# A top-k attention kernel: three of four mask passes on ScalarE, earlier flags, and the last batch set up in the first buffers

## What was changed

In the loop VectorE makes one mask of a group (k = 0) and ScalarE three (k = 1, 2, 3), now spread between its counts; the last three groups have all four masks on VectorE. `ND` holds this split. VectorE fetches the flags of group s-3 after the first selection instead of the second, and mask, evictions and selections stand in a new order. On TensorE the scores of tile 3 come after `exps` 6 to 11 and `values_of`. Batches 2 and 3 both use buffer set 0 (`SET`), the fourth one after the third, so that ring slot 2 comes free after batch 1; the selection of group 0 is moved in between the set-up of batch 3, and the loop begins at s = 3. The bias of the experts is split by GpSimd into three bf16 parts, multiplied by a bf16 copy of the choice in one pass, and added last instead of first.

```diff
+SET = (0, 1, 0, 0)
+USE = (1, 1, 2, 3)
+ND = [1] * (NG - 3) + [G] * 3
...
+        def masked(g, k):
+            if k < ND[g]:
+                return s_msk, sum(ND[:g]) + k + 1
+            return s_mska, sum(G - n for n in ND[:g]) + k - ND[g] + 1
...  # ScalarE, main loop
                 counts(s - 1, 0, 0)
+                if s == 3:
+                    key_second(3)
                 counts(s - 1, 0, 1)
                 if s >= 4:
                     copy_parts(s - 4, 1)
-                counts(s - 1, 1, 0)
-                counts(s - 1, 1, 1)
-                if s >= 3:
-                    exps(s - 3, 0, 3)
-                    masks(s - 3)
+                mask(s - 3, 1)
+                count(s - 1, 1, 0)
+                exps(s - 3, 0, 3)
+                count(s - 1, 1, 1)
+                count(s - 1, 1, 2)
+                exps(s - 3, 3, 6)
+                mask(s - 3, 2)
+                mask(s - 3, 3)
                 if s >= 4:
                     heads_out(s - 4, 1)
+                count(s - 1, 1, 3)
+                exps(s - 3, 6, 9)
                 counts(s - 1, 2, 0)
-                if s >= 3:
-                    exps(s - 3, 3, 6)
-                if s >= 3:
-                    exps(s - 3, 6, 9)
-                counts(s - 1, 2, 1)
-                if s >= 3:
-                    exps(s - 3, 9, 12)
-                    copy_parts(s - 3, 0)
-                    exps(s - 3, 12, 14)
-                    heads_out(s - 3, 0)
+                exps(s - 3, 9, 12)
+                count(s - 1, 2, 2)
+                exps(s - 3, 12, 14)
+                copy_parts(s - 3, 0)
+                count(s - 1, 2, 3)
+                heads_out(s - 3, 0)
...  # TensorE, main loop
-                if s >= 3:
-                    exps(s - 3, 6, 9)
+                exps(s - 3, 6, 12)
+                values_of(s - 3, 0)
                 scores(s, 3)
-                if s >= 3:
-                    exps(s - 3, 9, 12)
-                    values_of(s - 3, 0)
-                    add_parts(s - 3, 0)
-                    exps(s - 3, 12, 14)
+                exps(s - 3, 12, 14)
+                add_parts(s - 3, 0)
...  # VectorE, before the main loop (batch 3 with the selection of group 0)
+            select(0, 0)
+            candidates(0)
             x_statistics(3)
+            select(0, 1)
+            candidates(1)
             norm_x(3)
             copy_moments(3)
+            evict(2, 0)
...  # VectorE, main loop
-            for s in range(2, NG):
+            for s in range(3, NG):
+                select(s - 2, 0)
+                candidates(0)
+                fetch(s - 3)
+                select(s - 2, 2)
+                verify(s - 3)
+                cuts(s - 3)
+                mask(s - 3, 0)
                 evict(s, 0)
-                if s >= 2:
-                    candidates(2)
+                candidates(2)
+                select(s - 2, 1)
                 evict(s, 1)
-                if s >= 2:
-                    select(s - 2, 3)
-                    candidates(3)
+                candidates(1)
+                dve.drain()
+                select(s - 2, 3)
                 evict(s, 2)
-                if s >= 2:
-                    order(s - 2)
+                candidates(3)
+                order(s - 2)
                 evict(s, 3)
...  # TensorE, feed-forward: bias last, one bf16 product
-                    pe.matmul(ps_up(h, c), b1_at(c), oneT[h], start=(c % 2 == 0), stop=False)
+                    mm = pe.matmul(ps_up(h, c), b1_at(c), oneT_b[h], start=False, stop=(c % 2 == 1))
```

More of the change, by code:

```diff
@@ L181, in build @@
         gram = [r.take(D + 1) for r in sets]
-        xn, zq = xin, qres
+        xn, zq = xin, xnT
         cov = [a[:, 0:D] for a in gram]
         kbias = [sb(f"kbias{i}", [P, 1]) for i in range(2)]
-        kres = [arena[:, G * NK:G * NK + NK]] + [cT[b % 2] for b in range(1, B)]
+        kres = [arena[:, G * NK:G * NK + NK]] + [cT[SET[b]] for b in range(1, B)]
         used = [0]
@@ L213, in build @@
         rz, emx = each(QT * H), each(QT)
-        est, elog, eone = (tiles(each(QT * n)) for n in (6, NE, NE))
+        est, elog = (tiles(each(QT * n)) for n in (6, NE))
+        eone_all = carve(B * QT * 3 * 32 // 2, BF16)
+        eone = [eone_all[:, b * QT * 96:(b + 1) * QT * 96].rearrange("p (t n) -> p t n", t=QT) for b in range(B)]
         eag_all = carve(B * QT * 2).rearrange("p (b t s) -> p b t s", b=B, t=QT)
@@ L238, in w1_at @@
                     V_all[:, NE + e // 3, e % 3 * P:e % 3 * P + P])
+        b1_rows = V_all[:, KC - 2:KC, 0:NI // 2]
+        b1_parts = V_all[:, KC - 2:KC, NI // 2:NI // 2 + NI // 4].bitcast(BF16)
+        assert NI // 2 + NI // 4 <= (B - 1) * H * VD
+        KB = 64 + NE
         def b1_at(c):
[L242 to L248, removed]
+            return b1_parts[0:KB, c // 2, c % 2 * P:c % 2 * P + P]
+        oneT_b = [kst_flat[0:KB, b * T:b * T + T] for b in range(B)]
+        assert B * T <= 4 * NK
         s_const = sem("s_const")
@@ L318, in build @@
         s_epb = sem("s_epb")
+        s_ez = sem("s_ez")
+        s_b1 = sem("s_b1")
+        s_bi = sem("s_bi")
         s_hn = sem("s_hn")
@@ L447, in inputs, with input_columns @@
                 sp.dma_start(xin[i], x[b * L:b * L + L, :].rearrange("(t p) d -> p t d", p=P)).then_inc(s_px[i], 16)
[L448 to L451, removed]
+            def input_columns(b):
+                if b >= 2:
+                    sp.wait_ge(s_kp, b if b == 3 else b - 1)
+                    sp.wait_ge(s_vb, b if b == 3 else b - 1)
+                sp.dma_start(cT[SET[b]], ctxT[b * D:b * D + D, :]).then_inc(s_pct[SET[b]], 16)
             def query_rows(b):
@@ L465, in key_rows @@
                 for j in range(3):
-                    sp.dma_start(dst[:, j, :], kp[b % 2][j]).then_inc(s_pout[b % 2], 16)
-            inputs(0)
+                    sp.dma_start(dst[:, j, :], kp[SET[b]][j]).then_inc(s_pout[SET[b]], 16)
+            input_rows(0)
+            for dst, src in ((wk, WkT), (ident[:], ident_in)):
+                sp.dma_start(dst, src).then_inc(s_w, 16)
+            input_columns(0)
             for dst, src in ((wq, WqT), (wv, WvT), (bkc[:], column(bk)),
@@ L483, in _ @@
             stacked(1)
-            inputs(2)
+            input_rows(2)
+            input_columns(2)
+            stacked(2)
+            stacked(3)
+            query_rows(1)
+            key_rows(1)
+            input_rows(3)
+            stacked(4)
+            stacked(5)
+            query_rows(2)
+            key_rows(2)
+            input_columns(3)
+            stacked(6)
+            stacked(7)
+            highest(0)
+            query_rows(3)
+            key_rows(3)
+            highest(1)
             def first_layer():
@@ L493, in first_layer @@
                                  W1[e:e + n, :, 3 * P:].rearrange("e d n -> d e n")).then_inc(s_ew, 16)
-                sp.dma_start(V_all[0:NE, KC - 2, 0:3 * P], b1[:, 0:3 * P]).then_inc(s_ew, 16)
-                sp.dma_start(V_all[0:NE, KC - 1, 0:P], b1[:, 3 * P:]).then_inc(s_ew, 16)
-            for s in range(NG):
+                for r in range(0, 96, 32):
+                    sp.dma_start(b1_rows[r:r + NE, :, :], b1.rearrange("e (c n) -> e c n", c=2)).then_inc(s_ew, 16)
+            for s in range(3, NG):
                 if s + 1 < NG:
@@ L502, in _ @@
                     first_layer()
[L503 to L515, removed]
+                highest(s - 1)
+            sp.wait_ge(*masked(NG - 4, G - 1))
+            sp.wait_ge(*masked(NG - 3, G - 1))
             for b in range(B):
@@ L664, in shifted, with bias_parts @@
                                        vec.unsqueeze(1).broadcast_to([P, QT, D]), ALU.add).then_inc(s_ads, 1)
+            def bias_parts():
+                part = lambda r: (b1_parts[r:r + NE, :, :], b1_rows[r:r + NE, :, :])
+                pool.wait_ge(s_ew, 16 * 7)
+                pool.memset(b1_parts[0:KB, :, :], 0.0)
+                pool.drain()
+                for r in range(0, 96, 32):
+                    for i in range(r // 32 + 1):
+                        if i > 0:
+                            pool.tensor_tensor(part(r)[1], part(r)[1], part(r)[0], ALU.subtract)
+                            pool.drain()
+                        pool.tensor_copy(*part(r))
+                        pool.drain()
+                pool.drain().then_inc(s_b1, 1)
             def query_parts(b):
@@ L704, in _ @@
                 first_step(g, 1)
+                if 1 <= g <= 2:
+                    key_remainder(g + 1)
+                    search_starts(g + 1)
+                after_first(g)
+                if g == 0:
+                    search_starts(1)
+                second_step(g, 0)
                 if g == 0:
                     key_remainder(1)
[L707 to L711, removed]
                 second_step(g, 1)
+                if g <= 1:
+                    query_parts(g + 2)
                 third_step(g, 0)
-                if g == 0:
```

(163 more changed lines are left out.)

144 lines of the change are left out of this document (71 added, 73 removed).

## What the kernel has to compute

```python
# x: (4, 256, 128)   ctx: (4, 1601, 128)   16 heads of 8   topk = 800
x = x + attention(layernorm(x), ctx, ctx)
#   scores = einsum('bhqd,bhkd->bhqk', Q, K) / sqrt(8)
#   only the 800 largest of 1601 scores of each row enter the softmax; then @ V, @ Wo
x = x + ffn(layernorm(x))
#   the expert of each token is argmax(x @ Wr.T), one of 8
#   inter = gelu(x @ W1[e] + b1[e]);  y = inter @ Wo + bo + x;  layernorm with gamma, beta
```

## Baseline

| what | value |
|---|---|
| time, median of 3 runs | 1320.68 us |
| the profiled execution, its time | 1321.7 us |
| the profiled execution, its span | 1319.9 us |
| TensorE, VectorE, ScalarE, GpSimd busy over the span | 69%, 82%, 75%, 44% |
| busy from 600 to 1000 us, TensorE, VectorE, ScalarE, GpSimd | 279.93, 371.40, 353.77, 194.95 us |
| 384 counts on ScalarE | 620.9 us busy, 1627 ns each |
| 64 masks on VectorE, 64 on ScalarE | 1047 ns and 1627 ns each |
| mean granted clock of TensorE, 600 to 1000 us | 0.61 of full speed |

### Profiler output for the unedited kernel

How to read it: one execution, slowest core, us unless ns; L and a number is a source line. 1 busy time by engine, 2 the same in 40 slices (tenths; PEclk the granted TensorE clock), 3 DMA queues, 4 the chain that set the end, 5 groups by cost and what they waited for, 6 DMA issues and landing times.

```text
span 1319.9 us, 21151 instructions
## 1 busy us (share of the span) xinstructions
PE 914.8 (69%) x6024; PEld 576.9 (44%) x6024; DVE 1084.1 (82%) x3253; ACT 995.0 (75%) x1465; POOL 578.3 (44%) x1529
## 2 busy tenths in 40 slices
PE   6764277666666676777777666666767777578897
PEld 5542144334444444444444444444443444346676
DVE  4546999999999999999999999999999999876023
ACT  1353788998888888888888989999888888743410
POOL 3054644444444445545554444454455555430102
PEclk8866556666666656555565666556565555668899
DMA  5342011111111111111111111111111113100000
GB/s 175 108 155 76 4 17 18 17 18 18 18 17 18 17 19 17 17 18 17 15 15 15 20 15 18 18 17 18 18 17 18 17 12 79 18 2 9 7 0 16
DMA packets 74004, 37.30 MB, mean 28 GB/s; under 512 B 44653, under 2 KB 67202, under 8 KB 73866
## 3 DMA queue, kind: packets, MB, share of 16 engines
q1 hardware_dynamic: 73866, 35.78, 14.0%
HBM read 27.88 MB, written 7.87 MB: 27 GB/s over the span
## 4 chain that ended last, share of the span: by engine, by line
DVE 54%; PE 21%; issue 12%; ACT 5%; DVEq 5%; POOLq 1%; DMA 1%; POOL 1%; SPq 1%; ACTq 0%
DVE y L1496 13%; DVE cand L1502 12%; DVE arena L1690 12%; PE ps L1066 4%; DVE drop L1719 4%; PE ps L1069 4%; PE ps L1118 3%; DVE top L1510 3%; PE ps L1192 3%; DVE cand L1517 3%; ACT signs L801 3%; PE ps L1093 2%; DVE hits L1530 2%; PE ps L1084 2%; DVE hits L1532 1%
## 5 line engine op out<-in xcount | busy, mean ns | idle before, releaser
L801 ACT ACTIVATE signs<-arena,trial 128x1601 int8<-128x1601 f32 x384 | 620.9, 1627 | 27.1 <-DVE arena L1690 18.3
L1066 PE MATMUL ps<-qst,kst 74*128 74x256 bf16 (+1 forms) x832 | 319.5, 390 | 247.9 <-DVE drop L1719 193.6
L1069 PE MATMUL ps<-ident_b,drop 128*128 128x128 bf16 (+1 forms) x1664 | 322.6, 296 | 0.0
L814 ACT ACTIVATE arena<-ps 128x512 f32<-128x512 f32 (+1 forms) x448 | 228.4, 564 | 92.8 <-PE ps L1069 92.0
L1502 DVE MAX8 cand<-y 128x8 f32<-128x228 f32 (+1 forms) x896 | 280.0, 384 | 10.2
L1690 DVE TENSOR_SCALAR_CACHE_REDUCE arena<-ps,shift 128x1601 f32<-128x1601 f32 x128 | 240.5, 1879 | 36.6 <-PE ps L1118 30.2
L1069 PEld LDWEIGHTS ps<-ident_b,drop 128*128 128x128 bf16 (+1 forms) x1664 | 231.7, 139 | 45.2
L1066 PEld LDWEIGHTS ps<-qst,kst 74*128 74x128 bf16 (+1 forms) x832 | 116.6, 140 | 307.0 <-DMA qst<-tops 124.2
L1496 DVE SCALAR_TENSOR_TENSOR y<-arena,reach 128x1601 f32<-128x1601 f32 x128 | 242.2, 1892 | 2.4
L1118 PE MATMUL ps<-kst,qst 72*128 72x512 bf16 (+1 forms) x512 | 170.9, 479 | 46.7 <-DVE arena L1690 44.0
L1084 PE MATMUL ps<-arena,V_all 128*9 128x256 f32 (+1 forms) x1664 | 191.2, 547 | 0.0
(11 more groups left out here) (212 smaller groups left out, 1175.1 us busy)
## 6 DMA issues: line engine op xcount, KB each, us to landing
kst<-k_parts SPq DMA_DIRECT2D x192, 75.0 KB
k_parts<-arena SPq DMA_DIRECT2D x12, 400.2 KB, 3.1
arena<-in_ctxT SPq DMA_DIRECT2D x4, 800.5 KB, 6.3
arena<-in_ctx SPq DMA_DIRECT2D x4, 768.0 KB
qst<-q_parts SPq DMA_DIRECT2D x192, 12.0 KB
qst<-tops SPq DMA_DIRECT2D x128, 0.5 KB
V_all<-in_W SPq DMA_DIRECT2D x1, 1536.0 KB
q_parts<-drop SPq DMA_DIRECT2D x18, 64.0 KB, 1.6
```

The costliest lines, as they stand in the source:

```text
L801: act.activation(signs[:, k, :], S_at(g, k), ACT.Sign, bias=trial[:, col(t)], scale=-1.0, accum_out=sgn[r % 2][:, col(t)]).then_inc(s_cnt[ ...
L814: act.activation(PT[h][0:m, XC * j:XC * j + n, :], ps_x(x)[0:m, 0:n * L].rearrange("p (c q) -> p c q", c=n), ACT.Exp).then_inc(s_exp, 1)
L1066: pe.matmul(ps_x(x)[0:m, q:q + L], kst[0:3 * PART + 2, n % HR, c * P:c * P + m], qst[0:3 * PART + 2, n % HR, :], start=True, stop=False)
L1069: mm = pe.matmul(ps_x(x)[0:m, q + t * P:q + t * P + P], drop[h * QT + t][:, c * P:c * P + m], ident_b[:], start=False, stop=(t == QT - 1))
```

## Forecast, written ahead of the run

The prediction took VectorE to bound the main loop, at 33.8 us a turn. Loop -25 us, beginning -6 us and end -2 us took 1320.7 us to 1288 us, with a range from 1262 to 1314 us.

## Measured

New time over old: 1.023, so slower.

The changed kernel takes 1349.52 us, the median of 4 runs (1348.25 to 1356.52), against 1320.3 us before. The ratio is 1.023, with a 95% interval from 1.0195 to 1.027: slower by 2.3%. The profiled execution has a span of 1348.2 us. TensorE's mean granted clock over the span was 0.641 before and 0.646 after, so the loss is not one of the clock.

The account below looks back on a forecast made before the run.

Parts of the forecast that it names:

- I keep the 1.0 us wait and get 32.8 to 33.1 us a turn: Main loop: VectorE keeps its wait for scores; from 33.8 us a turn, about 29 turns gain 0.85 us each, -25 us.
- ScalarE can take it: Main loop: ScalarE, with some 3.9 us free in a turn, has room for one more mask of about 1.5 us.
- The worth of the moved mask: Main loop: taking one mask out of VectorE's turn saves it 1.0 us a turn.
- The later place of the scores of tile 3 should hide behind the sorting.: Main loop, TensorE: making the scores of tile 3 later should cost nothing, covered by the sorting; no size of its own.
- The strongest way to a slower time: Main loop: ScalarE's late masks hold back evictions of tiles 2 and 3 and exponentials; each turn grows 0.5 us, 1335 us.
- The start, -6 us: Beginning: group 0's selection fills VectorE's gaps; batch 3's serial set-up and first masks give part back; -6 us.
- The end, -2 us: End: one-pass bf16 bias takes some microseconds off TensorE, the last groups' masks put one or two on VectorE; -2 us.

## Afterwards

### Why the prediction was wrong

**The main cause.** The change was forecast to gain 33 us and lost 29. The loop came to be set by a ring of waits over ScalarE, GpSimd and TensorE: ScalarE's last count of a turn, then GpSimd's third step, its maxima and its flags (marks that tell where the sorting gave no sure threshold), then TensorE's sum of the flags and, behind it, the product of weights and values, then ScalarE's copy of that product, behind which the rest of its turn stands. In the turn read, a round took 24.8 us on ScalarE and 11.0 us on the way back; ScalarE stood idle 3.4 to 4.5 us for the product in each of the 28 turns. With GpSimd computing the flags before its last third step, and nothing else altered, the changed kernel took 1255.9 us instead of 1349.5, and a turn 32.1 us instead of 35.5.

**The step that failed: "I keep the 1.0 us wait and get 32.8 to 33.1 us a turn".** The forecast added up VectorE's and ScalarE's work and kept the waits of the old trace. They did not stay: VectorE's wait for scores was 0.8 us a turn in the changed kernel, a new wait of 2.4 us a turn for the flags came beside it, and with the flags computed earlier both were gone. The forecast did see that two nearly full engines would wait for each other through TensorE, but left GpSimd out, which is busy 44% of the span and had its longest waits for ScalarE. The diff puts the last count of a turn behind all exponentials; the flags stand behind that count in GpSimd's order, though they don't depend on it. They began 4.8 to 6.3 us after the end of the sorting, where it had been 0.1 us. Moving this count alone to the same place in the old kernel took it from 1320 to 1429 us; in the changed one, moving it forward past two exponentials and a copy gave 1312 us, and making the product before the sum of the flags 1318 us (one run each). Measured, the turn was 35.50 us.

**"ScalarE can take it", with 29.9 + 1.5 = 31.4 us of work.** Right. With the flags computed earlier ScalarE is busy 388 of 400 us, 31.2 us a turn, and a turn is 32.1 us. That is below the 32.8 forecast and near the 31.8 us that the forecast had for VectorE without any wait, since VectorE's wait for scores is then 0.3 us over 28 turns.

**The worth of the moved mask, about 1.0 us of VectorE a turn.** Right in direction, a third too large: with the flags computed earlier, one mask on VectorE and three on ScalarE make a turn 0.75 us shorter than two and two (1255.9 against 1276.6 us). In the change as it was, nothing of it could be seen.

**"The later place of the scores of tile 3 should hide behind the sorting."** Right: in all 28 turns of the changed kernel VectorE moved the scores of tile 3 without a wait for TensorE.

**The strongest way to a slower time, masks that hold back evictions and exponentials, at 1335 us.** Its direction came, not its mechanism: the masks were late because the copy in front of them waited 4.1 us a turn for the product and with it for the flags. TensorE's wait for ScalarE's masks is even longer with the flags computed earlier (112 us over 28 turns, against 100), while VectorE waits 0.3 us for scores there and ScalarE 5.0 us for its exponentials' input.

**The start, -6 us.** It was -7.5 us up to group 3. The selection of group 0 filled VectorE's gaps (39.5 us busy instead of 28.3 between 60 and 120 us) and brought it 25 us ahead, and the first turn gave 17 of them back, 8.9 in one wait for the stores of batch 3's keys.

**The end, -2 us.** It was -9.7 us, with TensorE busy 142.0 us in this part instead of 152.4. Which of its parts brought this, the bias in one bf16 product, fewer copies of the choice or all masks on VectorE, was not separated.

### What to carry to other kernels

When work is moved between the fixed orders of several engines, follow one whole round of the loop over all engines, the lightly loaded ones too: from an instruction, over every engine that stands between, back to the same instruction one turn later. An engine at 44% can set the turn if it starts a step late for no reason of data. After such a move, ask of each small step on GpSimd and TensorE what it really depends on, and put it in the order by that; here the block of ten short operations that makes the flags, moved ahead of two other blocks, was worth 94 us.

The Trainium skill (Perfetto Trace Analysis, Identifying the Most-Contended Engine) says that the engine with the highest occupancy should be optimized first. This case's trace agrees only once the flags are computed earlier: there a mask taken from VectorE, busy 382 of 400 us, made a turn 0.75 us shorter. In the changed kernel VectorE was busiest at 79% of the span, but no work was taken from it in the edits that made it faster; what helped is the other advice of that page (Optimization Strategy), to look at the gaps of an engine and find the instruction that ends them.

### What the runs showed that was not expected

Short GpSimd operations are stretched when they meet VectorE's selection, an operation with two inputs in SBUF. The maxima of a group (128x4) take 0.22 to 0.25 us in all 32 turns before the change. In the changed kernel those at 673.81 us took 1.84 us and ended at 675.65, just after the selection that ran from 673.68 to 675.56. The maxima met it in only 2 of 32 turns, but in each of the 28 turns of the loop some operation between the last count and the flags did: in 20 turns it was the pair that ends the third step, with 2.2 to 2.4 us instead of 0.7. So 1.2 to 1.7 us of the ring's way back were such a meeting. It is not what the change brought, for before the change the flags met a selection too (one step of theirs took 1.4 to 1.7 us in 28 of the 32 turns; after the change it took 0.20 us in all but one). The mean of the 128 first steps on GpSimd went from 644 to 943 ns for the same reason, as it seems; the turns of the changed kernel vary between 34.0 and 36.9 us, where those of before vary by 0.4 us, and how much of that comes from such meetings was not measured.

The Trainium skill (GPSIMD Engine Reference, Key points) says that GpSimd shares its SBUF interfaces with VectorE and contends with its instructions that are in a 2-port mode or have two SBUF inputs. The trace agrees for two inputs, and shows the size: the small operation doesn't run slower by a share, it ends when the large one ends. Nine operations recorded singly in the loop of the changed kernel were stretched so, and they ended 0.04 to 0.14 us after the selection. VectorE's masks, which read one tensor, do it too: in the kernel before, two GpSimd operations at 667.05 and 668.10 us took 0.88 and 0.80 us, where the same ones take 0.20 in the changed kernel, and the second ended at 668.90, just after the pair of masks that ran from 666.83 to 668.84.

The chain of waits did not name the cause. On the page of the changed kernel it is made up of GpSimd and of "issue":

```profile
issue 48%; POOLq 20%; POOL 19%; PE 7%; DVE 3%; ACT 1%; DMA 1%; DVEq 1%; SPq 0%; ACTq 0%
```

and with the flags computed before the last third step, where VectorE and ScalarE are busy 381 and 388 of 400 us, it is nearly the same:

```profile
issue 45%; POOLq 24%; POOL 17%; PE 8%; DVE 4%; ACT 1%; DVEq 1%; DMA 0%; SPq 0%; ACTq 0%
```

The longest pieces called "issue" in it are the times in which GpSimd waits for a count of ScalarE. The idle times in the timelines of the four engines, set side by side for one turn, did name it.
